# Causal three-tap convolution by four half-width products for each pair of times, in a language-model tower kernel

## The chip, the cores and the metric

The kernel runs on one core of a Trainium2 chip. The metric is the time of one execution on the device, in microseconds (us). An engine is called by its short name: PE is TensorE's matmul stream (PEld its weight loads), DVE is VectorE, ACT is ScalarE, POOL is GpSimd, SP is SyncE, which only issues DMAs here.

## The reference, cut to what matters

32 sequences of 512 tokens go through an embedding stage, an attention stage and a feed-forward stage. The embedding stage, which the change touches, is

```python
x = emb_table[sequences] * jnp.sqrt(128.) + positional_encoding(512, 128)
x = jnp.transpose(x, (0, 2, 1))                       # (B, 128 channels, 512 times)
xc = conv1d(pad(x, 2 on the left), conv_w)  + conv_b  # 3 taps, 128 -> 128 channels
y0 = concat([x,  einsum('bjt,jk->bkt', softmax(x,  axis=1), spos0)], axis=1)
y1 = concat([xc, einsum('bjt,jk->bkt', softmax(xc, axis=1), spos1)], axis=1)
h = concat([y0, y1], axis=1)                          # (B, 512, 512)
h = h + attention(layernorm(h))
h = h + layernorm(h) @ ternary(w_ffn).T + bias
```

So the convolution is out[t] = w0 x[t-2] + w1 x[t-1] + w2 x[t] + b, each w a 128x128 matrix.

## The kernel before, in words

Every float32 matrix product is done as three float16 products: each operand is split into a high half (ACT rounds it, `..._half`) and a rest (DVE or POOL subtracts, `..._rest`), and PE adds hi\*hi, hi\*lo and lo\*hi in float32 in PSUM. That is `split_product`, L574.

The work is a software pipeline over sequences, with one hand-written order of instructions for each engine. `step(b, p)` exists once in each engine's block. It does the attention of sequence b, queries and values of f = b+1, the extensions and the convolution of g = b+2, and the embedding of e = b+3. The prologue, step 0 and the last four steps are written out; the steps from b = 1 on run in a loop of two.

The order on PE in one step (L753): convolution(g) with 9 matmuls of 512 columns, scores of tiles 0 and 1, extension(g, 0), scores 2 and 3, the feed-forward product of b-1 (four tiles of 8 matmuls), queries(f) tiles 0 to 2, extension(g, 1), queries tile 3, attend(b) in four tiles, values(f) in four tiles. Scores, queries, attend and values take 12 matmuls a tile. All share eight PSUM banks: five for the products (`mm`), three (`fr`) for the convolution, the extensions and transposes. Before queries(f) tile 0 PE waits until the softmax exponential of score tile 3 has been taken, as both use the same bank (`prob_ready`, L772); extension(g, 0) overwrites `fr[0]` and waits for `h_conv_ready` (L598).

The order on ACT in one step (L1016): store_conv(g), the four score_exp and prob_half, query_half, ln1 work, n_half, then for each tile of the second layernorm: ln2_guess, ln2_normalise, n2_half. Between tile 1 and tile 2 stands store_x(e), L867: it copies the transposed embedding `x_t` to `x_hi` (L870) and to `h` (L873). The value_half of f come after it (L1068 to L1074).

The order on DVE in one step (L1369): wait for h_conv_ready, turn_conv(g) (L1107), embed(e) (L1088), score_shift(b, 0) (L1206), channel work of e, score_shift 1 to 3 with softmax work between, add_ffn, the row terms and query_rest, ln1, then add_attention(b, j), ln2_stats and ln2_scale for each tile j. Between ln2_stats of tile 2 and add_attention of tile 3 stands x_rest(e), L1155, which makes `x_lo` for the next step's convolution. Then value_rest(f, 0), ln2_scale(b, 3), value_rest 1 to 3.

POOL (L518) does add_ffn_bias, p_rest, sel_rest, gathers, add_attention_bias (L495: four operations, after the output of the sequence before has been stored), then n_rest(g, 0 to 2), n2_rest(b, 0), n_rest(g, 3), n2_rest(b, 1 to 3). SP (L367) issues every DMA transpose, the two-way spills of x and of the convolution, and the stores, one after another: transposes of p, of the selections, spill_x, stores, move_x, stores, and so on.

Of the kernel before, what the change touches and what calls it, by code (L numbers as in the profile page):

```python
# [14 lines left out]
P = 128  # L15
# [4 lines left out]
TAPS = 3  # L20
LN_EPS = 1e-5
# [26 lines left out]
def lm_tower(nc, ids, emb, pos, conv_w, conv_b, spos0, spos1, w_qkv, b_qkv, w_out_t, b_out, w_ffn_t, b_ffn, out):  # L48
# [6 lines left out]
    with ctx:  # L55
# [24 lines left out]
        b_wide = sb("b_wide", [P, 2, NT, P])  # L80
# [8 lines left out]
        attn_bias = sb("attn_bias", [P, T])  # L89
# [19 lines left out]
        x_hi = sb("x_hi", [P, PAD + T], F16)  # L109
        x_lo = sb("x_lo", [P, PAD + T], F16)  # L110
        h = [sb(f"h{p}", [P, NT, T]) for p in range(2)]
# [34 lines left out]
        below = pt_hi  # L146
        ln_eps = sb("ln_eps", [P, 1])
# [45 lines left out]
        x_split = sem("x_split")  # L193
# [5 lines left out]
        conv_ready = sem("conv_ready")  # L199
        h_conv_ready = sem("h_conv_ready")  # L200
# [52 lines left out]
        def _(sp):  # L253
# [187 lines left out]
        def _(pool):  # L441
            nc.gpsimd.memset(ident[:, :], 0.0).then_inc(ident_zeroed, 1)
            nc.gpsimd.memset(x_hi[:, 0:PAD], 0.0).then_inc(pads_zeroed, 1)
            nc.gpsimd.memset(x_lo[:, 0:PAD], 0.0).then_inc(pads_zeroed, 1)
# [128 lines left out]
        def _(pe):  # L573
# [7 lines left out]
            def convolution(g):  # L581
                pe.wait_ge(x_split, g + 1)
                if not early(g, 1):
                    pe.wait_ge(h_ext_ready, 2 * g)
                for k in range(TAPS):
                    nc.tensor.matmul(fr[0][:, :], conv_w_hi[:, k, :], x_hi[:, k:k + T], start=(k == 0), stop=False)  # L586
                    nc.tensor.matmul(fr[0][:, :], conv_w_hi[:, k, :], x_lo[:, k:k + T], start=False, stop=False)  # L587
                    last = nc.tensor.matmul(fr[0][:, :], conv_w_lo[:, k, :], x_hi[:, k:k + T],  # L588
                                            start=False, stop=(k == TAPS - 1))
                last.then_inc(conv_ready, 1)  # L590
# [80 lines left out]
            pe.wait_ge(pads_zeroed, 2)  # L671
# [6 lines left out]
            pe.wait_ge(small_split, 2)  # L678
# [125 lines left out]

            convolution(2)
            scores(0, 0, 0)
# [48 lines left out]
        def _(act):  # L855
# [19 lines left out]
            def store_conv(g, p):  # L875
                act.wait_ge(conv_ready, g + 1)
                nc.scalar.activation(h[p][:, CONV_BLK, :], fr[0][:, :], ACT.Identity, bias=conv_b_sb[:, :],
                                     scale=1.0 / W_UP).then_inc(h_conv_ready, 1)
# [82 lines left out]
            nc.scalar.activation(conv_w_hi[:, :, :], conv_w_sb[:, :, :], ACT.Copy, scale=W_UP  # L961
# [3 lines left out]
            nc.scalar.activation(x_hi[:, PAD:], fr[1][:, :], ACT.Copy)  # L965
            nc.scalar.activation(h[0][:, X_BLK, :], fr[1][:, :], ACT.Copy).then_inc(h_x_ready, 1)
            channel_exp(0, 0)
            sel_half(0, 0)
            store_conv(0, 0)
# [15 lines left out]
            for j in range(NT):  # L985
                ln1_normalise(0, 0, j)
            merged_half(vo_hi, 2, NT)
            merged_half(vo_hi, 3, NT)
            sel_half(1, 0)
            store_conv(1, 1)  # L990
# [21 lines left out]
            store_x(2, 0)  # L1012
            for j in range(NT):
                value_half(0, j)

            def step(b, p, QV=True, TW=True, FR=True, tiles=range(NT)):  # L1016
                f, g, e = b + 1, b + 2, b + 3
                if TW:
                    store_conv(g, p)
# [45 lines left out]
                n2_half(b, 2)  # L1065
                ln2_guess(b, 3)
# [20 lines left out]
        def _(dve):  # L1087
# [67 lines left out]
            def x_rest(g):  # L1155
# [342 lines left out]
```

## Time and profile before

| | us |
|---|---|
| median of 3 runs | 1721.55 (1719.18 to 1723.21) |
| the profiled execution | 1720.22 |
| its span | 1718.2 |
| PE busy in it | 1700.6 |
| DVE busy | 1243.5 |
| ACT busy | 906.3 |
| POOL busy | 985.4 |

The span is what the profiler shows between the first and the last instruction; the execution is 2.0 us longer. PE's 32 convolutions start 51.58 to 51.59 us apart from the fourth on. Matmuls are pipelined, so their recorded durations (379 ns for 512 columns) overlap; their cadence is the distance of their starts. A line number names the line of the kernel before.

### The profile page before, as it was taken

What the parts mean: (1) busy time and instruction counts of PE and PEld (TensorE: products, weight loads), DVE (VectorE), ACT (ScalarE), POOL (GpSimd) and SP (SyncE); (2) the same over time, 40 slices, a digit from 0 to 9 for tenths busy, and PEclk for the clock granted to TensorE, in tenths of its full rate; (3) what the DMA queues carried; (4) which work ended last, traced back from release to release, by engine and by line L of the source; (5) the groups of instructions that cost most, each with busy time, mean ns of one, the idle gap of its engine ahead of it and who ended that gap; (6) DMA issues with size and microseconds to landing.
All of it is one profiled execution on the core that took longest, in us unless ns stands there. A gap on an engine that the chain in (4) does not pass through costs nothing.

```text
span 1718.2 us, 28771 instructions
## 1 busy us (share of the span) xinstructions
PE 1700.6 (99%) x7802; PEld 773.2 (45%) x7802; DVE 1243.5 (72%) x2974; ACT 906.3 (53%) x1771; POOL 985.4 (57%) x869
## 2 busy tenths in 40 slices
PE   8989999999999999999999999999999999999999
PEld 4434444444444444444444444444444444444444
DVE  5777776677777677776777776777777787776655
ACT  4455465555565555465555565555565555565533
POOL 3455655565656565656565656565656565655444
PEclk9999999999999999999999999999999999999999
DMA  5245545445544445444445444445445445544434
GB/s 187 56 93 123 112 106 124 117 122 122 116 101 122 119 116 128 112 108 122 111 121 128 115 105 121 114 121 126 115 102 124 117 117 128 109 110 112 94 83 108
DMA packets 552500, 197.06 MB, mean 115 GB/s; under 512 B 491536, under 2 KB 523280, under 8 KB 552464
## 3 DMA queue, kind: packets, MB, share of 16 engines
q1 hardware_dynamic: 548368, 188.24, 45.6%
q0 software_dynamic: 4096, 8.40, 2.3%
q8 instruction: 16, 0.26, 0.1%
q14 instruction: 20, 0.16, 0.0%
HBM read 30.81 MB, written 49.55 MB: 47 GB/s over the span
## 4 chain that ended last, share of the span: by engine, by line
PE 96%; DVE 1%; DMA 1%; ACT 1%; issue 0%; SPq 0%; POOL 0%; DVEq 0%; POOLq 0%
PE mm L576 25%; PE mm L577 25%; PE mm L578 25%; PE mm L649 6%; PE mm L650 6%; PE fr L586 1%; PE fr L587 1%; PE fr L588 1%; PE mm L657 1%; PE fr L603 1%; PE mm L665 1%; PE fr L605 1%; PE fr L604 1%; PE mm L730 0%; DMA pt_lo<-w_sb 0%
## 5 line engine op out<-in xcount | busy, mean ns | idle before, releaser
L492 POOL TENSOR_TENSOR n_lo<-w_sb,n_hi 128x512 f16<-128x512 f32 x128 | 149.0, 1164 | 223.7 <-ACT n_hi L930 223.3
L485 POOL TENSOR_TENSOR w_sb<-w_sb 128x512 f16<-128x512 f32 x128 | 156.2, 1220 | 209.4 <-ACT w_sb L952 207.6
L934 ACT ACTIVATE q_hi<-mm,q_bias 128x512 f16<-128x512 f32 x128 | 87.7, 687 | 240.7 <-PE mm L578 240.7
L945 ACT ACTIVATE w_sb<-mm,s_bias 128x512 f32<-128x512 f32 x128 | 87.7, 685 | 219.9 <-DVE s_bias L1216 219.9
L576 PE MATMUL mm<-vo_hi,nt_hi 128*128 128x512 f16 x512 | 194.1, 379 | 1.6 <-DVE q_lo L1197 1.6
L576 PE MATMUL mm<-nt_hi,m_hi 128*128 128x512 f16 x512 | 194.6, 380 | 0.0
L577 PE MATMUL mm<-nt_lo,m_hi 128*128 128x512 f16 x512 | 194.6, 380 | 0.0
L578 PE MATMUL mm<-nt_hi,m_lo 128*128 128x512 f16 x512 | 194.5, 380 | 0.0
L576 PE MATMUL mm<-v_hi,pt_hi 128*128 128x512 f16 x512 | 194.1, 379 | 0.4 <-DMA pt_lo<-w_sb 0.4
L577 PE MATMUL mm<-vo_lo,nt_hi 128*128 128x512 f16 x512 | 194.0, 379 | 0.0
L578 PE MATMUL mm<-vo_hi,nt_lo 128*128 128x512 f16 x512 | 194.0, 379 | 0.0
L576 PE MATMUL mm<-nt_hi,q_hi 128*128 128x512 f16 x512 | 194.0, 379 | 0.0
L577 PE MATMUL mm<-nt_lo,q_hi 128*128 128x512 f16 x512 | 194.0, 379 | 0.0
L578 PE MATMUL mm<-nt_hi,q_lo 128*128 128x512 f16 x512 | 194.0, 379 | 0.0
L577 PE MATMUL mm<-v_lo,pt_hi 128*128 128x512 f16 x512 | 194.0, 379 | 0.0
L578 PE MATMUL mm<-v_hi,pt_lo 128*128 128x512 f16 x512 | 194.0, 379 | 0.0
L650 PE MATMUL mm<-tern,n2t_lo 128*128 128x512 f16 x496 | 188.0, 379 | 0.0
L649 PE MATMUL mm<-tern,n2t_hi 128*128 128x512 f16 x496 | 188.0, 379 | 0.0
L462 POOL DMA_INDIRECT gathered_sb<-in_emb,idx x128 | 136.5, 1066 | 58.6 <-issue 32.6
L1203 DVE TENSOR_TENSOR v_lo<-mm,v_hi 128x512 f16<-128x512 f32 x128 | 82.5, 685 | 114.5 <-ACT v_hi L939 114.5
L1197 DVE SCALAR_TENSOR_TENSOR q_lo<-mm,q_bias,q_hi 128x512 f16<-128x512 f32 x128 | 95.1, 748 | 83.6 <-ACT q_hi L934 82.9
L478 POOL TENSOR_TENSOR n_lo<-n,n_hi 128x512 f16<-128x512 f32 x124 | 141.4, 1162 | 22.4 <-ACT n_hi L917 22.1
(149 smaller groups left out, 3366.9 us busy)
## 6 DMA issues: line engine op xcount, KB each, us to landing
out_h<-res SPq DMA_DIRECT2D x64, 256.0 KB, 2.6
out_h<-w_sb SPq DMA_DIRECT2D x64, 256.0 KB, 2.6
x_turn<-x_blk SPq DMA_DIRECT2D x31, 256.0 KB, 2.6
x_t<-x_turn SPq DMA_DIRECT2D x124, 64.0 KB
conv_turn<-conv_blk SPq DMA_DIRECT2D x30, 256.0 KB, 2.4
conv_t<-conv_turn SPq DMA_DIRECT2D x120, 64.0 KB, 1.9
w_sb<-in_w_qkv SPq DMA_DIRECT2D x8, 256.0 KB, 4.3
gathered_sb<-in_emb,idx POOLq DMA_INDIRECT x128
```

Source lines behind the costliest of these rows:

```text
L462: nc.gpsimd.indirect_dma_start(out=gathered_sb[:, c, :], out_offset=None, in_=emb, in_offset=bass.IndirectOffsetOnAxis(ap=idx[:, c:c + 1], ...
L478: nc.gpsimd.tensor_tensor(out=n_lo[:, j, :], in0=n[:, j, :], in1=n_hi[:, j, :], op=ALU.subtract).then_inc(n_split, 1)
L485: nc.gpsimd.tensor_tensor(out=p_lo[:, j, :], in0=prob[:, j, :], in1=p_hi[:, j, :], op=ALU.subtract).then_inc(p_split, 1)
L492: nc.gpsimd.tensor_tensor(out=n2_lo[:, j, :], in0=n2[:, j, :], in1=n2_hi[:, j, :], op=ALU.subtract).then_inc(n2_split, 1)
L576: nc.tensor.matmul(dst[:, :], a_hi(c), b_hi(c), start=(c == 0), stop=False)
L577: nc.tensor.matmul(dst[:, :], a_hi(c), b_lo(c), start=False, stop=False)
L578: last = nc.tensor.matmul(dst[:, :], a_lo(c), b_hi(c), start=False, stop=(c == NT - 1))
L649: nc.tensor.matmul(dst[:, :], t_hi[:, c, half(j)], tern[:, c, :], start=(c == 0), stop=False)
L650: last = nc.tensor.matmul(dst[:, :], t_lo[:, c, half(j)], tern[:, c, :], start=False, stop=(c == NT - 1))
L934: nc.scalar.activation(q_hi[:, j, :], mm[QUERY_BANK[j]][:, :], ACT.Identity, bias=q_bias[:, j:j + 1]).then_inc(q_high, 1)
L945: nc.scalar.activation(prob[:, j, :], mm[SCORE_BANK[j]][:, :], ACT.Exp, bias=s_bias[:, j:j + 1], scale=SCALE, accum_out=p_sum[:, j:j + 1]) ...
L1197: nc.vector.scalar_tensor_tensor(out=q_lo[:, j, :], in0=mm[QUERY_BANK[j]][:, :], scalar=q_bias[:, j:j + 1], in1=q_hi[:, j, :], op0=ALU.add ...
```

## The change

The output for an even time and the one after it come from four products of 256 columns (one for each pair of times) in place of three of 512. With a = x[t-2], b = x[t-1], c = x[t], d = x[t+1]: out[t] = w0 (a-c) + (w0+w1+w2)(b+c)/2 + (w0+w2-w1)(c-b)/2 and out[t+1] = -w2 (b-d) + (w0+w1+w2)(b+c)/2 - (w0+w2-w1)(c-b)/2. PE does 12 matmuls of 256 columns in place of 9 of 512. DVE makes the four operands of each sequence from `h` (form_pairs), ACT rounds them (pair_half, 1024 elements a partition), DVE takes the rest (pair_rest), and after PE ACT makes two signed copies of the last product with the bias (conv_side) and DVE adds everything up into `h` (join_conv). The operands now come from `h`, so `x_hi`, `x_lo` and their two operations go. store_conv goes as well. Some setup tensors share space with others.

```diff
 def move_x(e):                      # SP
-    sp.wait_ge(x_split, e)
-    settle()
...
 def convolution(g):                 # PE
-    pe.wait_ge(x_split, g + 1)
+    pe.wait_ge(pair_split, g + 1)
     if not early(g, 1):
         pe.wait_ge(h_ext_ready, 2 * g)
-    for k in range(TAPS):
-        nc.tensor.matmul(fr[0][:, :], conv_w_hi[:, k, :], x_hi[:, k:k + T], start=(k == 0), stop=False)
-        nc.tensor.matmul(fr[0][:, :], conv_w_hi[:, k, :], x_lo[:, k:k + T], start=False, stop=False)
-        last = nc.tensor.matmul(fr[0][:, :], conv_w_lo[:, k, :], x_hi[:, k:k + T], ...)
+        pe.wait_ge(softpos_step[1], SOFTPOS_STEPS * g - 3)
+    for u in range(4):
+        dst = fr[u // 2][:, (u % 2) * HALF:(u % 2 + 1) * HALF]
+        nc.tensor.matmul(dst, conv_u_hi[:, u, :], pair_hi[:, u, :], start=True, stop=False)
+        nc.tensor.matmul(dst, conv_u_hi[:, u, :], pair_lo[:, u, :], start=False, stop=False)
+        last = nc.tensor.matmul(dst, conv_u_lo[:, u, :], pair_hi[:, u, :], start=False, stop=True)
     last.then_inc(conv_ready, 1)
...
 def store_x(g, p):                  # ACT
     act.wait_ge(x_moved, 64 * g)
-    act.wait_ge(conv_ready, g)
-    nc.scalar.activation(rows(x_hi[:, PAD:]), moved_rows(), ACT.Copy)
...
-def store_conv(g, p):
-    act.wait_ge(conv_ready, g + 1)
-    nc.scalar.activation(h[p][:, CONV_BLK, :], fr[0][:, :], ACT.Identity, bias=conv_b_sb[:, :], ...)
+def pair_half(g):                   # ACT
+    act.wait_ge(pair_ready, 3 * g + 3)
+    if not early(g, 1):
+        act.wait_ge(conv_ready, g)
+    nc.scalar.activation(pair_hi[:, :, :], pair[:, :, :], ACT.Copy).then_inc(pair_high, 1)
+
+def conv_side(g):                   # ACT
+    act.wait_ge(conv_ready, g + 1)
+    if not early(g, 1):
+        act.wait_ge(join_ready, g)
+    for e in range(2):
+        nc.scalar.activation(side[:, e, :], fr[1][:, HALF:], ACT.Identity, bias=conv_b_sb[:, :],
+                             scale=(1.0 - 2.0 * e) / W_UP).then_inc(side_ready, 1)
...
 def step(b, p, ...):                # ACT
     if TW:
-        store_conv(g, p)
+        conv_side(g)
...
     ln2_normalise(b, p, 2)
     n2_half(b, 2)
+    if FR:
+        pair_half(e)
     ln2_guess(b, 3)
...
-def x_rest(g):                      # DVE
-    dve.wait_ge(h_x_ready, g + 1)
-    nc.vector.tensor_tensor(out=rows(x_lo[:, PAD:]), in0=moved_rows(), in1=rows(x_hi[:, PAD:]), ...)
+def form_pairs(g, p):               # DVE
+    dve.wait_ge(h_x_ready, g + 1)
+    if not early(g, 1):
+        dve.wait_ge(pair_high, g)
+    x = h_pad[p]
+    nc.vector.tensor_tensor(out=pair[:, 0:2, :].rearrange("p e i -> p i e"),
+                            in0=x[:, 0:T].rearrange("p (i e) -> p i e", e=2),
+                            in1=x[:, PAD:PAD + T].rearrange("p (i e) -> p i e", e=2), op=ALU.subtract)
+    at_odd = x[:, 1:1 + T].rearrange("p (i e) -> p e i", e=2)
+    nc.vector.tensor_tensor(out=pair[:, 2, :], in0=at_odd[:, 0, :], in1=at_odd[:, 1, :], op=ALU.add)
+    nc.vector.tensor_tensor(out=pair[:, 3, :], in0=at_odd[:, 1, :], in1=at_odd[:, 0, :], op=ALU.subtract)
+
+def pair_rest(g):                   # DVE
+    dve.wait_ge(pair_high, g + 1)
+    if not early(g, 1):
+        dve.wait_ge(conv_ready, g)
+    nc.vector.tensor_tensor(out=pair_lo[:, :, :], in0=pair[:, :, :], in1=pair_hi[:, :, :],
+                            op=ALU.subtract).then_inc(pair_split, 1)
+
+def join_conv(g, p):                # DVE
+    dve.wait_ge(side_ready, 2 * g + 2)
+    nc.vector.scalar_tensor_tensor(out=join[:, :, :],
+                                   in0=fr[1][:, 0:HALF].unsqueeze(1).to_broadcast([P, 2, HALF]),
+                                   scalar=1.0 / W_UP, in1=side[:, :, :], ...).then_inc(join_ready, 1)
+    dve.wait_ge(join_ready, g + 1)
+    nc.vector.scalar_tensor_tensor(out=h[p][:, CONV_BLK, :].rearrange("p (i e) -> p i e", e=2),
+                                   in0=fr[0][:, :].rearrange("p (e i) -> p i e", e=2), scalar=1.0 / W_UP,
+                                   in1=join[:, :, :].rearrange("p e i -> p i e"), ...).then_inc(h_conv_ready, 1)
+    dve.wait_ge(h_conv_ready, g + 1)
...
 def step(b, p, ...):                # DVE
     if TW:
-        dve.wait_ge(h_conv_ready, g + 1)
+        join_conv(g, p)
         turn_conv(g, p)
...
     ln2_stats(b, p, 2)
     if FR:
-        x_rest(e)
+        form_pairs(e, 1 - p)
     add_attention(b, p, 3)
     ln2_scale(b, 2)
     ln2_stats(b, p, 3)
+    if FR:
+        pair_rest(e)
     if QV:
         value_rest(f, 0)
```

In the prologue three small operations make the sums of the taps, the tap weights are rounded in three pieces, the calls stand at corresponding places, and convolution(2) stands behind scores(0, 0, 0) and no longer ahead of it.

## Rows read from the trace of the kernel before

**Rows 1.** The page: busy time of PE, and its granted clock in 40 slices.

```profile
PE 1700.6 (99%) x7802; PEld 773.2 (45%) x7802; DVE 1243.5 (72%) x2974; ACT 906.3 (53%) x1771; POOL 985.4 (57%) x869
...
PEclk9999999999999999999999999999999999999999
```

**Rows 2.** Waits of PE: for whom, us in total, times, longest.

```profile
PE fr L603 <- DMA sel_t_lo<-sel_n_lo: 7.3, 1, 7.3
```

**Rows 3.** Timeline of PE (start, duration): one convolution, what follows it, and the next.

```profile
805.85 0.38 PE L586 MATMUL fr<-x_hi,conv_w_hi 128*128 128x512 f16 x1
...
807.79 0.38 PE L576 MATMUL mm<-nt_hi,q_hi 128*128 128x512 f16 x1
...
857.43 0.38 PE L586 MATMUL fr<-x_hi,conv_w_hi 128*128 128x512 f16 x1
```

**Rows 4.** Groups by line: form, count, busy us and mean ns, idle before.

```profile
L1226 DVE SCALAR_TENSOR_TENSOR res<-mm,p_rcp,res 128x512 f32<-128x512 f32 x64 | 47.7, 745 | 24.5 <-PE mm L578 22.3 <-POOL w_sb L502 1.1
...
L1157 DVE TENSOR_TENSOR x_lo<-x_t,x_hi 128x512 f16<-128x512 f32 x31 | 25.1, 811 | 71.7 <-ACT h L873 71.7
...
L710 PE MATMUL fr<-b_qkv_sb,w_sb 128*128 128x1 f32 x32 | 3.8, 240 | 0.0
...
L1274 DVE SCALAR_TENSOR_TENSOR spos_lo<-spos_sb,spos_hi 128x256 f16<-128x256 f32 x1 | 0.4, 416 | 0.0
L963 ACT ACTIVATE spos_hi<-spos_sb 128x256 f16<-128x256 f32 x1 | 0.4, 400 | 0.0
```

**Rows 5.** Timeline of DVE over the boundary of two steps (convolutions at 1012.20, 1063.78).

```profile
1056.65 0.75 DVE L1226 SCALAR_TENSOR_TENSOR res<-mm,p_rcp,res 128x512 f32<-128x512 f32 x1
...
1064.30 1.89 DVE L1203 TENSOR_TENSOR v_lo<-mm,v_hi 128x512 f16<-128x512 f32 x3 [2.03 <-ACT v_hi L939]
1066.76 0.71 DVE L1110 STREAM_TRANSPOSE conv_blk<-h 128x512 uint32<-128x512 uint32 x1 [0.58 <-ACT h L877]
1067.40 0.65 DVE L1096 SCALAR_TENSOR_TENSOR xe<-gathered_sb,pos_sb 128x512 f32<-128x512 f32 x1
1068.61 0.69 DVE L1211 TENSOR_REDUCE s_max<-mm 128x1 f32<-128x512 f32 x1 [0.56 <-PE mm L578]
```

**Rows 6.** Timeline of ACT over the same boundary, and its last exponential.

```profile
1054.86 0.63 ACT L870 ACTIVATE x_hi<-x_t 128x512 f16<-128x512 f32 x1
1055.39 0.61 ACT L873 ACTIVATE h<-x_t 128x512 f32<-128x512 f32 x1
1058.30 0.81 ACT L923 ACTIVATE w_sb<-res,rstd 128x512 f32<-128x512 f32 x1 [2.29 <-DVE rstd L1249]
1059.14 0.63 ACT L930 ACTIVATE n_hi<-w_sb 128x512 f16<-128x512 f32 x1
...
1062.30 0.81 ACT L923 ACTIVATE w_sb<-res,rstd 128x512 f32<-128x512 f32 x1 [1.63 <-DVE rstd L1249]
...
1079.78 0.69 ACT L945 ACTIVATE w_sb<-mm,s_bias 128x512 f32<-128x512 f32 x1
```

**Rows 7.** Timeline of PE's first query matmul in the step that begins at 1063.78.

```profile
1083.64 0.38 PE L576 MATMUL mm<-nt_hi,m_hi 128*128 128x512 f16 x1
```

**Rows 8.** Timeline of SP's queue in that step: the third transpose of p_hi.

```profile
1078.89 1.19 SPq L326 DMA_TRANSPOSE pt_hi<-w_sb  x1
```

**Rows 9.** Timeline of POOL in that step: attention bias, then the rests.

```profile
1095.01 4.95 POOL L502 TENSOR_TENSOR res<-h,attn_bias 128x512 f32<-128x512 f32 x4 [4.97 <-DMA out_h<-res]
1101.32 3.39 POOL L478 TENSOR_TENSOR n_lo<-n,n_hi 128x512 f16<-128x512 f32 x3 [1.36 <-ACT n_hi L917]
1104.68 1.16 POOL L492 TENSOR_TENSOR n_lo<-w_sb,n_hi 128x512 f16<-128x512 f32 x1
```

**Rows 10.** Timeline of POOL and DVE in two other steps, where they overlap.

```profile
281.66 1.15 POOL L492 TENSOR_TENSOR n_lo<-w_sb,n_hi 128x512 f16<-128x512 f32 x1
...
282.24 1.12 DVE L1157 TENSOR_TENSOR x_lo<-x_t,x_hi 128x512 f16<-128x512 f32 x1 [2.23 <-ACT h L873]
...
630.70 1.19 DVE L1177 SCALAR_TENSOR_TENSOR rstd<-rstd 128x4 f32<-128x4 f32 x1
```

More of the change, by code:

```diff
@@ L20 @@
 TAPS = 3
+HALF = T // 2
 LN_EPS = 1e-5
@@ L108, in lm_tower @@
         sel_t_lo = [sb(f"sel_t_lo{w}", [P, NT, P], F16) for w in range(2)]
-        x_hi = sb("x_hi", [P, PAD + T], F16)
-        x_lo = sb("x_lo", [P, PAD + T], F16)
-        h = [sb(f"h{p}", [P, NT, T]) for p in range(2)]
+        h_pad = [sb(f"h{p}", [P, PAD + NT * T]) for p in range(2)]
+        h = [t[:, PAD:].rearrange("p (j t) -> p j t", j=NT) for t in h_pad]
+        pair = sb("pair", [P, 4, HALF])
+        pair_hi = sb("pair_hi", [P, 4, HALF], F16)
+        pair_lo = sb("pair_lo", [P, 4, HALF], F16)
+        side = sb("side", [P, 2, HALF])
+        join = sb("join", [P, 2, HALF])
         res = [sb("res0", [P, NT, T]), w_sb[:, 2 * NT:3 * NT, :]]
@@ L964, in _ @@
             act.wait_ge(first_x_turned, 1)
-            nc.scalar.activation(x_hi[:, PAD:], fr[1][:, :], ACT.Copy)
             nc.scalar.activation(h[0][:, X_BLK, :], fr[1][:, :], ACT.Copy).then_inc(h_x_ready, 1)
+            pair_half(0)
             channel_exp(0, 0)
             sel_half(0, 0)
-            store_conv(0, 0)
+            conv_side(0)
             merged_half(m_hi, 0, 0)
@@ L986, in _ @@
                 ln1_normalise(0, 0, j)
+            pair_half(1)
             merged_half(vo_hi, 2, NT)
@@ L989, in _ @@
             sel_half(1, 0)
-            store_conv(1, 1)
+            conv_side(1)
             for j in range(NT):
@@ L1012, in _ @@
             store_x(2, 0)
+            pair_half(2)
             for j in range(NT):
@@ L1264, in _ @@
             dve.wait_ge(tower_loaded, 80)
+            nc.vector.tensor_tensor(out=taps[:, 0, :], in0=conv_w_sb[:, 0, :], in1=conv_w_sb[:, 2, :], op=ALU.add
+                                    ).then_inc(taps_step, 1)
+            dve.wait_ge(taps_step, 1)
+            nc.vector.tensor_tensor(out=taps[:, 1, :], in0=taps[:, 0, :], in1=conv_w_sb[:, 1, :], op=ALU.add
+                                    ).then_inc(taps_step, 1)
+            nc.vector.tensor_tensor(out=taps[:, 2, :], in0=taps[:, 0, :], in1=conv_w_sb[:, 1, :], op=ALU.subtract
+                                    ).then_inc(taps_step, 1)
             for part in range(2):
@@ L1278, in _ @@
             channel_shift(0, 0)
-            dve.wait_ge(h_x_ready, 1)
-            nc.vector.tensor_tensor(out=x_lo[:, PAD:], in0=fr[1][:, :], in1=x_hi[:, PAD:],
-                                    op=ALU.subtract).then_inc(x_split, 1)
+            form_pairs(0, 0)
+            pair_rest(0)
             channel_softmax(0, 0)
             ln1_stats(0, X_BLK)
-            dve.wait_ge(h_conv_ready, 1)
+            join_conv(0, 0)
             ln1_stats(0, CONV_BLK)
@@ L1304, in _ @@
             ln1_finish_stats(0)
-            x_rest(1)
             ln1_scale(0)
+            form_pairs(1, 1)
             merged_rest(vo_lo, vo_hi, 1, NT)
+            pair_rest(1)
             channel_softmax(1, 0)
@@ L1318, in _ @@
                                         in1=nt_hi[0][:, :, half(j)], op=ALU.subtract).then_inc(first_nt_split, 1)
+            join_conv(1, 1)
             dve.wait_ge(bias_mm_ready, 1)
@@ L1322, in _ @@
             embed(2)
-            dve.wait_ge(h_conv_ready, 2)
             ln1_stats(1, X_BLK)
@@ L1356, in _ @@
             ln1_scale(1)
-            x_rest(2)
+            form_pairs(2, 0)
+            pair_rest(2)
+            value_rest(0, 0)
             dve.wait_ge(tern_step, 3)
@@ L1360, in _ @@
                                     ).then_inc(tern_step, 1)
-            value_rest(0, 0)
             dve.wait_ge(tern_step, 4)
```

63 lines of the change are left out of this document (41 added, 22 removed).

## The prediction

> **What bounds the kernel now.** The busy table comes first: PE is busy for 99% of the span at a granted clock in its upper tenth, which is the 2.4 GHz level [rows 1]. PE's waits come next: beside the start, the one that counts is 7.3 us, once, in step 0 [rows 2]. Then the cadence: a convolution's nine matmuls take 807.79 - 805.85 = 1.94 us, 0.216 us each, and the next convolution starts 51.58 us after the first [rows 3]. A step has 239 matmuls of 512 columns (9 + 48 + 3 + 32 + 48 + 3 + 48 + 48), and 239 x 0.216 = 51.6. In the loop PE never waits, so shorter work on PE is worth its full length, as long as all that feeds PE keeps up. The other views (timelines of DVE, ACT, SP and POOL over one step boundary) are read for how much room there is.
>
> **PE's part.** Nine matmuls go, 1.94 us. Twelve of 256 columns come. No row shows an f16 matmul of 256 columns. Below it can't be under half of 0.216 (0.108), as the columns are streamed at that rate; above it can't be over 0.216. The matmuls of one column in f32 are nearly all weight load, and 32 of their records keep PE busy for 3.8 us, 0.12 each at most [rows 4], so a weight load alone costs no more than about that. I take 0.110, the row nearest to it being the cadence of 0.216 halved: 1.31 us a convolution, 0.63 us less. Over 32 convolutions that is 20 us, the most that there is to gain. A step that PE sets would last 51.59 - 0.63 = 50.95 us.
>
> **What comes to the other engines.** I count from the start of a convolution on PE, in the step from 1012.20 to 1063.78.
>
> ACT: x_hi's copy goes, which moves the copy to h 0.53 us earlier (1055.39 - 1054.86) [rows 6]. pair_half comes, 1024 elements: between one operation of 512 (0.63) and two (1.26); from 0.40 for 256 [rows 4] and 0.63 for 512 the slope gives 1.05. The two half-width copies of conv_side take about 0.8 in place of 0.69.
>
> DVE: x_rest goes (0.69). form_pairs comes: one operation of 512 and two of 256, 0.61 + 0.34 + 0.34 = 1.3 us spacing if nothing disturbs them (0.69 and 0.42 long, less 0.08 of overlap between neighbours) [rows 4]. pair_rest: 1024 elements, between 0.69 and 1.38, by slope 1.22. join_conv: two like L1226, 0.75 each [rows 4], the second waiting for the first. In sum some 3.3 us more on DVE in each step where DVE is idle for some 15 (1718.2 - 1243.5 over 32 steps) [rows 1]. That looks like cover, but the idle time lies in other places.
>
> SP: one wait fewer ahead of move_x, and it had long been fulfilled; no DMA is added or moved. I cost it at nothing. POOL gets nothing in the loop. In the prologue three small operations and smaller weight pieces stand where DVE and ACT wait for loads and gathers anyway: nothing, with 1 us as the other end.
>
> **The chain across the boundary.** Let x be the start of add_attention of tile 3, 1056.65 in the trace [rows 5]. Before: ln2_normalise of tile 2 at x + 1.65, n2_half at x + 2.49, ln2_normalise of tile 3 at x + 5.65 [rows 6], the three value_rests end at x + 9.54, turn_conv, embed, and score_shift 0 at x + 11.96 [rows 5]. After: pair_half is put behind n2_half and runs from x + 3.02 to x + 4.07; DVE waits for it in pair_rest, x + 4.1 to x + 5.4, and only then value_rest 0 and ln2_scale of tile 3. Tile 3's normalise comes at x + 6.93, the value_rests end at x + 10.8, join_conv at x + 12.3, turn_conv and embed follow (0.64 and 0.65 to 1.2), and score_shift 0 starts at x + 14.2. Behind it DVE is dense, so everything keeps this distance: the fourth exponential ends 11.86 after score_shift 0 (1079.78 + 0.69 - 1068.61) [rows 5, 6], at x + 26.1. PE needs it before the first query matmul, 19.86 after the convolution's start [rows 7], now 19.22. So PE is not held up only if x + 26.15 <= 50.95 + 19.22, that is **x <= 44.0**. Before, x was 44.45 here, and the same need was met with 3 us to spare. The nearer needs (pair_rest's end x + 5.45 against 50.95; h_conv_ready x + 12.35 against extension(g, 0)) allow x up to 45.5 and 45.1.
>
> **What x becomes.** Undisturbed, form_pairs starts when h is copied: 1055.39 + 0.61 - 1012.20 = 43.80 before, less 0.53 and 0.63, so 42.65; x = 43.95, just in time. But POOL is working at that moment. Its phase follows from the same chain: the third transpose of p starts 10.28 after score_shift 0, and the attention bias 16.12 after that [rows 8, 9], through SP's queue and the landing of the stores. With x + 14.2 and a step that lasts 50.95 + (x - 44.0), the bias starts at about 33.6 in every step, whatever x is. It lasts 4.9; three n_rest end at 41.9, and three more operations follow to 45.3, 1.12 apart [rows 9]. form_pairs at 42.65 falls right into them.
>
> What that costs: an x_rest that began at 282.24 while a POOL operation ran to 282.81 took 1.12 us and not 0.69, and a DVE operation of four elements took 1.19 us beside the attention bias [rows 10]; each of those has two inputs in SBUF, while L1226, with one input in PSUM, takes 0.745 throughout [rows 4]. So each of the three operations of form_pairs waits for the POOL operation under way, and POOL comes in between: 0.0 to 1.1 for the first and, while POOL has work, about 0.9 (its 1.15 less the overlap of neighbours) for the second and for the third. Below, none waits: x = 43.95. Above, all three wait in full: x = 46.8. With the bias at 33.2 to 34.3 I find 45.85 to 46.8; I take x = 45.9, the low end, because the phase is that of a chain with many links.
>
> The Trainium skill (SBUF — State Buffer, section "SBUF: two separate sides") describes this as an exclusive lock between GpSimd and a VectorE operation with two SBUF inputs, held for the whole instruction, where the loser blocks fully. Taken alone it would let the three additions cost up to 4.7 us, an estimate from POOL's 1.15 each; reckoned without it they cost 1.3 us, and the change would bring nearly its full 20 us. The rows of this case agree with a block and have POOL and VectorE take turns, which is what my number uses.
>
> **The sum.** x = 45.9 holds PE up by 1.9 us a step: 50.95 + 1.9 = 52.85, 1.26 more than before, in the 28 steps that form pairs for a next one: +35 us. Step 0, where PE already waits for a chain through x_rest and the value_rests, gets longer by some of 1.2 (pair_rest), 1.05 (pair_half) and 1.5 (join): +3. The convolutions outside give 3 x 0.63: -2. From 1720.2 for the profiled execution that is 1756; the median of the runs lies 1.3 above it: **1757 us**. With x from 45.1 to 46.8 this case spans 1735 to 1778.
>
> **Rivals.** (1) Faster: form_pairs finds POOL idle, or two of my links are half a microsecond too long. For it: the undisturbed x of 43.95 meets 44.0, and DVE's idle share is 28%. Against: the rows that put POOL there. Then PE stays the bound, 1721.5 - 20 + 1 = 1702. The decisive point is the length of form_pairs: under 1.4 us. Chance 0.21. (2) The ring of SP, stores, attention bias and n_rest holds the step: from n_lo's first transpose SP is dense for some 28.7 us to the third p_hi, then 16.1 to the bias and 6.2 back to n_lo, 51.0 in all, against 50.95 wanted. It gives 51.0 to 51.3 a step, 1704 to 1713. Chance 0.08. (3) One wait behind POOL, x = 44.6: the stall of 0.6 eats the gain, 1722. Chance 0.10, half of it within the bound of no change. (4) The change doesn't shorten the convolution, since a matmul of 256 columns takes as long as one of 512: +0.65 a step, 1742. Nothing speaks for it but that no row shows one. Chance 0.03. The forecast keeps 0.58.
>
> **How the numbers follow.** About 0.2% (3.4 us) is what a measurement of this kernel can tell from no change. Faster: (1), (2) and a little of (3), 0.31. Same: 0.05. Slower: the forecast, (4) and the rest of (3), 0.64. The range must reach into both: 1701 to 1772 leaves out the upper end of the forecast's own span and the best of (1).
>
> **What the profile of the changed kernel would show.** Right: convolutions on PE start some 52.8 us apart; a convolution's twelve matmuls are 0.108 to 0.11 apart; form_pairs takes over 2.5 us, its second and third operations recorded far above 0.42; PE waits before the first query matmul for an exponential, and perhaps before the convolution for pair_rest; the granted clock stays at the upper level. Wrong: steps of 51 us with no waits of PE (rival 1), or with the attention bias later in each step (rival 2), or matmuls 0.2 apart (rival 4). What would make the prediction wrong is one number, the room of the fourth exponential against the first query: it is x <= 44.0 by a chain of some fifteen links.

## The result, and the profile after

The changed kernel is slower by more than the forecast said: 1787.1 us (1785.1 to 1791.8), against 1721.0 for the kernel before on the same chip, a ratio of 1.039 (95% interval 1.037 to 1.041). The forecast was 1757, its range ended at 1772. The profiled execution's span is 1785.1 us, 66.9 more than before.

The page, first three kinds of lines: span, busy time, and the queue that brings instructions (packets, MB, share). The page of before shows 20 such packets.

```profile
span 1785.1 us, 29284 instructions
...
PE 1705.1 (96%) x7898; PEld 780.4 (44%) x7898; DVE 1354.0 (76%) x3139; ACT 922.8 (52%) x1805; POOL 966.0 (54%) x869
...
q14 instruction: 80, 0.66, 0.1%
```

PE's busy share fell from 99% [rows 1] to 96%. The timeline of PE, starts of convolutions (L603), of the scores behind them (L590) and of an extension (L619):

```profile
146.09 0.27 PE L603 MATMUL fr<-pair_hi,conv_u_hi 128*128 128x256 f16 x1
...
306.81 0.27 PE L603 MATMUL fr<-pair_hi,conv_u_hi 128*128 128x256 f16 x1
306.92 0.27 PE L604 MATMUL fr<-pair_lo,conv_u_hi 128*128 128x256 f16 x1
...
308.12 0.38 PE L590 MATMUL mm<-nt_hi,q_hi 128*128 128x512 f16 x1
...
359.02 0.28 PE L603 MATMUL fr<-pair_hi,conv_u_hi 128*128 128x256 f16 x1 [0.36 <-DVE pair_lo L1205]
...
365.30 0.38 PE L592 MATMUL mm<-nt_hi,q_lo 128*128 128x512 f16 x1
368.10 0.38 PE L619 MATMUL fr<-sel_t_hi,spos_hi 128*128 128x512 f16 x1 [2.42 <-DVE h L1215]
...
1646.96 0.27 PE L603 MATMUL fr<-pair_hi,conv_u_hi 128*128 128x256 f16 x1
```

A convolution is 308.12 - 306.81 = 1.31 us where [rows 3] had 1.94: PE's part works. But the 28 steps of the steady part last (1646.96 - 146.09) / 28 = 53.60 us each, against 51.59, and they aren't alike: steps of about 52.1 and about 55.3 take turns. In the longer ones PE waits 2.42 us for `h`, the output of the join. DVE's timeline shows why; the first three rows lead to the join in the shorter step, the others to the join in the longer one (L1287 is add_attention of tile 3, the last two or three rows the value rests and the join):

```profile
300.72 0.74 DVE L1287 SCALAR_TENSOR_TENSOR w_sb<-mm,p_rcp,w_sb 128x512 f32<-128x512 f32 x1
...
309.66 1.89 DVE L1264 TENSOR_TENSOR v_lo<-mm,v_hi 128x512 f16<-128x512 f32 x3 [2.03 <-ACT v_hi L961]
311.46 0.68 DVE L1210 SCALAR_TENSOR_TENSOR join<-fr,side 128x512 f32<-128x512 f32 x1
...
353.36 0.74 DVE L1287 SCALAR_TENSOR_TENSOR res<-mm,p_rcp,res 128x512 f32<-128x512 f32 x1
...
357.45 1.34 DVE L1205 TENSOR_TENSOR pair_lo<-pair,pair_hi 128x1024 f16<-128x1024 f32 x1 [1.67 <-ACT pair_hi L892]
...
362.49 1.89 DVE L1264 TENSOR_TENSOR v_lo<-mm,v_hi 128x512 f16<-128x512 f32 x3 [2.03 <-ACT v_hi L961]
366.54 0.69 DVE L1210 SCALAR_TENSOR_TENSOR join<-fr,side 128x512 f32<-128x512 f32 x1 [2.17 <-issue]
367.26 0.69 DVE L1215 SCALAR_TENSOR_TENSOR h<-fr,join 128x512 f32<-128x512 f32 x1
```

In both steps the value rests end at the same distance behind add_attention 3, 10.8 us (309.66 + 1.89 - 300.72) and 11.0 us (362.49 + 1.89 - 353.36). In the second DVE then stands still for 2.17 us, and "issue" means that it waited for nothing the profile shows. Between the two stands the branch back to the head of the loop, which holds two steps. In DVE's waits this is one row, twelve times 2.2: `join <- issue`, 26.2 us. Before, there was no such row. Together with the 80 packets of the instruction queue, 60 more than before and so five for each of the twelve branches back, it says that DVE's own program was fetched again behind the branch.

The waits of PE (for whom, us in total, times, longest):

```profile
PE fr L619 <- DVE h L1215: 32.6, 14, 3.3
PE fr L619 <- DMA sel_t_lo<-sel_n_lo: 18.1, 12, 7.6
PE mm L590 <- ACT w_sb L967: 10.0, 21, 0.5
PE fr L603 <- DVE pair_lo L1205: 6.8, 8, 2.3
```

And the groups of the operations that form the pairs and add up (count, busy, mean ns, idle before):

```profile
L1191 DVE TENSOR_TENSOR pair<-h 128x512 f32<-128x512 f32 x32 | 49.8, 1557 | 55.7 <-ACT h L886 55.7
...
L1196 DVE TENSOR_TENSOR pair<-h 128x256 f32<-128x256 f32 x32 | 27.0, 844 | 0.0
...
L1210 DVE SCALAR_TENSOR_TENSOR join<-fr,side 128x512 f32<-128x512 f32 x32 | 21.9, 684 | 27.0 <-issue 26.2 <-ACT side L899 0.8
...
L1198 DVE TENSOR_TENSOR pair<-h 128x256 f32<-128x256 f32 x32 | 14.1, 440 | 0.0
```

### The profile page after: what moved, and what is told of

It is laid out like the page before. It is cut to its first block, busy times and chain, and to the rows that moved or that the text cites. A ratio compares the mean times of both kernels' runs of the same rounds, so it can differ in the third digit from the quotient of the medians.

```text
span 1785.1 us, 29284 instructions
## 1 busy us (share of the span) xinstructions
PE 1705.1 (96%) x7898; PEld 780.4 (44%) x7898; DVE 1354.0 (76%) x3139; ACT 922.8 (52%) x1805; POOL 966.0 (54%) x869
## 4 chain that ended last, share of the span: by engine, by line
PE 35%; DVE 25%; issue 13%; ACT 13%; SPq 8%; DMA 3%; DVEq 1%; POOL 1%; ACTq 1%; POOLq 0%
PE mm L590 10%; PE mm L591 10%; PE mm L592 10%; ACT w_sb L945 5%; DVE v_lo L1264 4%; SPq L343 2%; SPq L340 2%; DMA sel_t_lo<-sel_n_lo 2%; ACT pair_hi L892 2%; PE mm L665 2%; PE mm L666 2%; DVE s_max L1272 2%; DVE pair_lo L1205 2%; DVE pair L1196 1%; DVE rstd L1306 1%
## 5 line engine op out<-in xcount | busy, mean ns | idle before, releaser
L506 POOL TENSOR_TENSOR n_lo<-w_sb,n_hi 128x512 f16<-128x512 f32 x128 | 158.3, 1237 | 268.1 <-ACT n_hi L952 268.0
L590 PE MATMUL mm<-nt_hi,m_hi 128*128 128x512 f16 x512 | 194.9, 381 | 10.0 <-ACT w_sb L967 10.0
L590 PE MATMUL mm<-nt_hi,q_hi 128*128 128x512 f16 x512 | 197.6, 386 | 0.0
L590 PE MATMUL mm<-vo_hi,nt_hi 128*128 128x512 f16 x512 | 194.1, 379 | 1.6 <-DVE q_lo L1258 1.6
L590 PE MATMUL mm<-v_hi,pt_hi 128*128 128x512 f16 x512 | 194.0, 379 | 0.0
L945 ACT ACTIVATE w_sb<-res,rstd 128x512 f32<-128x512 f32 x64 | 52.0, 813 | 130.1 <-DVE rstd L1310 130.1
```

Of the source, the lines that this page charges most:

```text
L506: nc.gpsimd.tensor_tensor(out=n2_lo[:, j, :], in0=n2[:, j, :], in1=n2_hi[:, j, :], op=ALU.subtract).then_inc(n2_split, 1)
L590: nc.tensor.matmul(dst[:, :], a_hi(c), b_hi(c), start=(c == 0), stop=False)
L945: nc.scalar.activation(n2[:, j, :], res[p][:, j, :], ACT.Identity, bias=rstd2[:, 4, j:j + 1], scale=rstd2[:, 3, j:j + 1]).then_inc(n2_read ...
```

## The experiments

Three questions were asked: what is the shorter convolution worth by itself, what makes DVE stand still, and what do the pairs cost on DVE. Line numbers are those of each kernel.

**PE alone.** The kernel before, with its matmuls of 512 columns replaced by twelve of 256:

```diff
-for k in range(TAPS):               # 9 products of 512 columns
+for u in range(4):                  # 12 of 256
+    k, s = u % 2, (u // 2) * (T // 2)
```

> The kernel before with only TensorE's convolution changed to twelve products of 256 columns (half by half, two of the three taps; the third tap is left out); everything of the other engines stays. If the 0.63 us that the shorter convolution gives up is a gain of the step as the prediction took it, steps go from 51.59 to about 50.96 us and the kernel to 1701 to 1704 us, ratio 0.988 to 0.990. If another wait ends last right behind it (a ring of stores and bias, the selection rows' DMA), it stays at 1710 to 1721 us.

1704.7 us, ratio 0.990 (0.989 to 0.992), just above the first answer's 1701 to 1704. The steps last 50.95 to 50.96 us but for two, so nothing else held them; convolution 3, the last ahead of the steady part, starts 2.9 us later than before (138.11 against 135.22). Of the 20 us, 16 can be had. The rival with a second wait right behind is out.

**DVE's loop body moved.** The changed kernel with idle instructions on DVE ahead of everything:

```diff
+for i in range(64):
+    nc.vector.memset(junk[:, i:i + 1], 0.0)
 dve.wait_ge(consts_ready, 3)
```

> The changed kernel with 64 one-column memsets on VectorE ahead of its first wait, so that the loop body is placed 64 instructions later in VectorE's program; nothing in the loop is different. Theory A (the extra time is an instruction refetch where VectorE branches back): the 2.4 us in which VectorE stands still behind each branch goes, h's convolution rows are ready about 2.4 us sooner in every second step, the steps become alike at 52.3 to 53.2 us, the kernel takes 1750 to 1772 us, and the instruction queue moves nothing in the loop. Rival B (the long steps come from the two steps' own orders, the branch is a coincidence): steps still alternate 52.1 and 55.3 us, 1787 us within 3.

Both theories missed: 1817.1 us, ratio 1.056 (1.054 to 1.057). Nothing in the loop had changed, only where it lies. Its DVE timeline has a second stall:

```profile
477.43 0.69 DVE L1210 SCALAR_TENSOR_TENSOR join<-fr,side 128x512 f32<-128x512 f32 x1 [2.52 <-issue]
479.95 0.69 DVE L1215 SCALAR_TENSOR_TENSOR h<-fr,join 128x512 f32<-128x512 f32 x1 [1.82 <-issue]
```

The same idea on the kernel before, with 32 of them:

> The kernel before with 32 one-column memsets on VectorE ahead of its first wait: its loop body then lies at instructions 229 to 527 of VectorE's program in place of 197 to 495, as the changed kernel's lies at 220 to 528. Theory A: VectorE stands still for 2 to 3 us behind each of the loop's branches, the instruction queue shows packets in the loop, and as the first scores' rows of h were ready 2 us ahead of TensorE in that kernel, the time goes up by less than 13 x 2.4 = 31 us: 1722 to 1750 us. Rival B (no refetch): 1721 us within 3, no packets in the loop.

1722.0 us, ratio 1.001, 20 packets: no refetch. The places named in that expectation were a count of the source's operations and were wrong; those in the table below are the compiled program's. Next came the size: seven waits of DVE fewer in each step, each on something that a later or earlier wait also covers,

```diff
-                dve.wait_ge(pair_high, g)          # form_pairs; pair_rest: conv_ready
-                dve.wait_ge(ln1_step, at + 8)      # ln1_scale
-                dve.wait_ge(ln2_step, at + 2)      # ln2_scale, four times
```

> The changed kernel with seven waits of VectorE fewer in each step, all on things that another wait already covers; no computing operation is left out or moved. The run with the memsets showed that the loop's place in the program isn't what counts (1817 us, stalls behind two instructions after the branch). Theory C: what counts is the size of VectorE's loop body. With its waits it is 488 instructions before and 508 after, and some register arithmetic on top; here it is 494. If the size is it, the instruction queue moves nothing in the loop, the 2.4 us ahead of the join's first operation go, and the time is 1745 to 1770 us. Rival D (the stall belongs to the branch or to the join's wait, whatever the size): 1780 to 1790 us, packets as in the changed kernel.

1760.7 us, ratio 1.023 (1.022 to 1.025), 20 packets, no row with "issue" in DVE's waits. It looked like the size. The reverse, on the kernel before, once with waits and once with operations:

```diff
+for _ in range(16): dve.wait_ge(consts_ready, 3)              # first of the two kernels
+for i in range(12): nc.vector.memset(junk[:, i:i + 1], 0.0)   # second
```

> The kernel before with 16 more waits on VectorE at the head of each step, all on a semaphore that was satisfied long ago, so that its loop body has 520 instructions with its waits in place of 488. Theory C: the instruction queue shows some 4 to 5 packets per turn of the loop and VectorE stands still for 2 to 3 us behind each branch; TensorE then waits on h in some steps, as the slack ahead of the first scores was about 2 us: 1722 to 1760 us. Rival D: no packets, 1719 to 1728 us.

> The kernel before with twelve one-column memsets on VectorE at the head of each step; nothing is left out. With its waits counted as instructions the loop body grows from 488 to 512, and with the register arithmetic it is longer than the changed kernel's. The run with satisfied constant waits didn't bring the refetch, so either such waits don't take a place of their own in VectorE's program or size isn't the cause. Theory C (size of the body in real instructions): the instruction queue shows packets in the loop and VectorE stands still for 2 to 3 us behind the branch in every second step, beside some 0.8 us per step for the memsets themselves; this kernel had slack there, so the time goes up by less than 13 x 3 us: 1724 to 1760 us. Rival D (the wait or the join behind the branch): no packets, 1719 to 1730 us.

1720.9 and 1721.6 us, 20 packets each. Bodies longer than the changed kernel's brought no refetch: size alone fell too. What was left was the place again, counted in the compiled program, where register arithmetic and some waits take places of their own (64 bytes each; 80 packets with 0.66 MB are 128 instructions each). The second stall in the run with 64 memsets marks a border: the join (L1210) is instruction 334 of the compiled program there, the wait behind it 335 and `h` of L1215 336. I take 335 as the border. Three kernels tested that:

> The changed kernel with 96 one-column memsets ahead of VectorE's first wait (the run with 64 of them was slower, 1817 us). Counted in VectorE's compiled program, the loop body is instructions 267 to 598 in the changed kernel (packets in the loop), 331 to 662 with 64 memsets (packets, and a second stall at instruction 335), 255 to 570 with the fewer waits, 236 to 553, 268 to 585, 245 to 578 and 249 to 590 in the kernel before with none, 32 memsets, more waits and more memsets (none with packets). All of it fits Theory E: the program is fetched in pieces of 128 instructions that begin at 207, 335, 463, 591 and so on, and a loop body that lies in three of them stays, one that lies in four is fetched again on each turn. Here it is 363 to 694, three pieces. Theory E: no packets in the loop, no stall behind the branch, 1755 to 1766 us as with the fewer waits. If size alone or the waits count: packets, 1787 us or more.

> The kernel before with 64 one-column memsets ahead of VectorE's first wait: the loop body lies at 300 to 617, in four pieces, where 32 memsets left it in three (1722 us). Theory E: the instruction queue shows 4 to 5 packets per turn of the loop, VectorE stands still for about 2 us behind the branch, and the time goes up by what the slack of some 2 us does not cover, on 13 turns: 1722 to 1755 us. If it is something of the changed kernel's code instead: no packets, 1720 to 1724 us.

> The changed kernel with the seven waits fewer (1760.7 us, no packets), and 32 one-column memsets ahead of VectorE's first wait: the loop body moves from 255 to 570 to 287 to 602, into four pieces. Theory E: packets and the stall come back, 1780 to 1800 us. If the missing waits were what helped: 1757 to 1765 us.

1759.5 us (ratio 1.023) with 22 packets, 1720.7 us (ratio 1.000) with 80 packets, and 1785.3 us (ratio 1.038) with 80. The packets and the stalls came out as Theory E says all three times. The time did in the first and the third; the kernel before was forecast at 1722 to 1755 us with the refetch and didn't get slower at all. The unit was then tested against a rule of the Trainium skill, named in the expectation:

```diff
+for i in range(168): nc.vector.memset(junk[:, i:i + 1], 0.0)
```

> The changed kernel with 168 one-column memsets ahead of VectorE's first wait: the loop body is instructions 435 to 766 of VectorE's program. Counted in pieces of 128 from 335, it lies in four (335, 463, 591, 719); counted in pages of 256 that begin at 335 and 591, it lies in two. All runs so far fit both counts. Theory E (three pieces stay, four don't): packets in the loop and the stall are back, 1783 to 1815 us. Theory F (the Trainium skill, Runtime: NRT & Kernel Launch, section Instruction fetch mechanics: a branch to a target outside the two pages of 256 instructions at hand is fetched again): no packets in the loop, 1755 to 1764 us.

1783.6 us, ratio 1.037 (1.035 to 1.039), 82 packets, 28.6 us of `join <- issue`: Theory E again. The kernels of this question in one table; "pieces" counts those of 128 instructions with borders at 207, 335, 463, 591 and 719 in which the loop body lies.

| kernel | loop body, instructions | pieces | packets | us |
|---|---|---|---|---|
| before | 236 to 553 | 3 | 20 | 1721 |
| before, 16 waits a step more | 245 to 578 | 3 | 20 | 1720.9 |
| before, 12 memsets a step more | 249 to 590 | 3 | 20 | 1721.6 |
| before, moved by 32 | 268 to 585 | 3 | 20 | 1722.0 |
| before, moved by 64 | 300 to 617 | 4 | 80 | 1720.7 |
| changed, fewer waits | 255 to 570 | 3 | 20 | 1760.7 |
| changed, fewer waits, moved by 32 | 287 to 602 | 4 | 80 | 1785.3 |
| **changed** | 267 to 598 | 4 | 80 | 1787.1 |
| changed, moved by 64 | 331 to 662 | 4 | 81 | 1817.1 |
| changed, moved by 96 | 363 to 694 | 3 | 22 | 1759.5 |
| changed, moved by 168 | 435 to 766 | 4 | 82 | 1783.6 |

The changed kernel's body reaches eight instructions into a fourth piece. The kernels further down fit as well: those with the fewer waits (bodies from 255 or 256 to 570 or 571) have 20 or 21 packets, the one with 64 memsets and another order (331 to 662) has 81. The places of the borders were found from the seven kernels run before the one moved by 96, and tested with that one and the three after it.

Of the kernel before moved by 64, the page, DVE's timeline behind the branch, and PE's waits:

```profile
q14 instruction: 80, 0.66, 0.1%
```

```profile
345.99 0.71 DVE L1110 STREAM_TRANSPOSE conv_blk<-h 128x512 uint32<-128x512 uint32 x1 [2.54 <-issue]
```

```profile
PE fr L603 <- DMA sel_t_lo<-sel_n_lo: 7.3, 2, 7.0
```

DVE stands still there just as long (2.54 us, twelve times, 30.0 us in all), and the time doesn't change at all: no wait of PE grew by more than 0.2 us. In the kernel before, ACT wrote `h` of the convolution, and what DVE does behind the branch had room. In the changed kernel the first thing behind the branch is the join, and PE's extension waits for it. So the refetch costs the changed kernel 28 us (1787.1 against 1759.5) and would have cost the old one nothing.

The Trainium skill (Runtime: NRT & Kernel Launch, section "Instruction fetch mechanics") says that a taken branch whose target lies outside the present window of two pages (16 KiB, 256 instructions each) forces a fetch of the target's page before execution can go on. The stall and the packets agree. The size doesn't: with a window of two pages of 256 the kernel moved by 168 (435 to 766, borders 335 and 591) would have been free of it, and it has 82 packets. No other placing of borders 256 apart fits all eleven kernels either. The measurement decides: packets of 128 instructions, three of them stay.

**What the pairs cost.** The changed kernel with fewer waits, and the three operations on two columns each:

```diff
-                nc.vector.tensor_tensor(out=pair[:, 0:2, :]..., in0=x[:, 0:T]..., in1=x[:, PAD:PAD + T]..., ...)
+                nc.vector.tensor_tensor(out=pair[:, 0, 0:2], in0=x[:, 0:2], in1=x[:, 2:4], op=ALU.subtract)
```

> The run with seven waits fewer, and the three operations that form the pairs shrunk to two columns each (what they leave out: the pair values; the rest reads zeros). They still read two operands from SBUF and stand at the same place. If it is the turn at the port behind GpSimd's burst that delays add_attention 3, the three small ones still wait for it, and the step is shorter by the operations' own time at most where they run free: 1735 to 1765 us. If the delay is their own work (about 2.7 us), they cost nothing and add_attention 3 comes at 43 to 44 us: 1702 to 1720 us.

1720.7 us, ratio 1.000 (0.999 to 1.000), far below the first answer and just above the second; a step is 51.35 us on the mean. So most of the price hangs on the operations' own length, 40 us of it (1760.7 - 1720.7), but the timeline shows both at work (the first three rows from one step, the others from another):

```profile
600.15 0.87 DVE L1190 TENSOR_TENSOR pair<-h 128x2 f32<-128x2 f32 x1 [1.74 <-ACT h L887]
600.95 0.15 DVE L1192 TENSOR_TENSOR pair<-h 128x2 f32<-128x2 f32 x1
601.02 0.15 DVE L1194 TENSOR_TENSOR pair<-h 128x2 f32<-128x2 f32 x1
...
752.64 1.16 POOL L493 TENSOR_TENSOR n_lo<-n,n_hi 128x512 f16<-128x512 f32 x1
753.21 0.61 DVE L1190 TENSOR_TENSOR pair<-h 128x2 f32<-128x2 f32 x1 [1.74 <-ACT h L887]
...
753.75 1.19 DVE L1192 TENSOR_TENSOR pair<-h 128x2 f32<-128x2 f32 x1
753.76 1.16 POOL L507 TENSOR_TENSOR n_lo<-w_sb,n_hi 128x512 f16<-128x512 f32 x1
754.86 0.15 DVE L1194 TENSOR_TENSOR pair<-h 128x2 f32<-128x2 f32 x1
```

A two-column operation takes 0.15 us when nothing disturbs it, and 0.61 and 1.19 when a POOL operation is under way: it ends when POOL's ends (752.64 + 1.16 = 753.80 and 753.76 + 1.16 = 754.92). That is the block the forecast reckoned with, shown without the operation's own work. Add_attention of tile 3 starts 43.5 to 45.4 us into the step, 44.4 on the mean.

**The order.** On DVE the pairs were put behind add_attention 3 and tile 3's statistics, and ln2_scale of tile 3, which had stood behind value_rest 0, ahead of pair_rest. On ACT the guess for tile 3 was put ahead of pair_half. The edit on DVE:

```diff
-                if FR: form_pairs(e, 1 - p)
                 add_attention(b, p, 3)
                 ln2_scale(b, 2)
                 ln2_stats(b, p, 3)
+                if FR: form_pairs(e, 1 - p)
+                ln2_scale(b, 3)
                 if FR: pair_rest(e)
                 if QV: value_rest(f, 0)
-                ln2_scale(b, 3)
```

With the 64 memsets, and so with the refetch; then with the fewer waits and without it; then the same with ACT's old order:

> The changed kernel with the 64 memsets and another order on two engines: on VectorE the three operations that form the pairs come behind add_attention 3 and the statistics of tile 3 in place of ahead of them, on ScalarE the guess for tile 3 comes ahead of the high halves of the pairs. If the turn of VectorE and GpSimd at the SBUF port ahead of add_attention 3 is what delays x by 1.5 us and the chain behind it, x comes at 43.8 to 45 us into the step, TensorE meets no wait on h's convolution rows, and the kernel takes 1702 to 1725 us. If only the sum of VectorE's work counts, it stays within 5 us of the run with the memsets alone.

> Both edits together: the pairs formed behind add_attention 3 and the statistics of tile 3, ScalarE's guess for tile 3 ahead of the pairs' high halves, and the seven waits fewer. The run with that order and the refetch took 1745.7 us, with 51 us of VectorE's idle time behind the branch. If both effects are what they look like: 1702 to 1718 us, faster than the kernel before. If the order's gain came only through hiding the refetch: 1735 to 1750 us.

> The reordered kernel with the fewer waits (1713.0 us) with ScalarE's order put back: the pairs' high halves ahead of the guess for tile 3. If VectorE's order alone brings x from 46.8 to 40.9 us, the time stays at 1711 to 1718 us. If ScalarE's order is needed too (ScalarE would stand at the pairs until 46.4 us, the scale of tile 3 comes 2 us later, and with it pair_rest and the values' rests), the join comes late and the time is 1725 to 1750 us.

1745.7 us (ratio 1.014); 1713.0 us (ratio 0.995, interval 0.994 to 0.996); 1712.0 us (0.995, 0.994 to 0.996). The first lay 20 us above its range, since its body was moved by 64 and still refetched. The second is faster than the kernel before, by half a per cent; ACT's order does nothing. What of the gain belongs to the pairs' new place and what to ln2_scale's, no run separates. DVE's timeline of the second, in the step that begins at 659.41:

```profile
700.31 0.72 DVE L1282 SCALAR_TENSOR_TENSOR w_sb<-mm,p_rcp,w_sb 128x512 f32<-128x512 f32 x1
...
703.23 1.04 DVE L1189 TENSOR_TENSOR pair<-h 128x512 f32<-128x512 f32 x1
704.11 0.41 DVE L1194 TENSOR_TENSOR pair<-h 128x256 f32<-128x256 f32 x1
704.44 1.38 DVE L1196 TENSOR_TENSOR pair<-h 128x256 f32<-128x256 f32 x1
...
706.95 1.22 DVE L1201 TENSOR_TENSOR pair_lo<-pair,pair_hi 128x1024 f16<-128x1024 f32 x1 [0.25 <-ACT pair_hi L892]
```

Add_attention 3 now starts 40.90 us into the step: it needn't wait for `h` (703.23) any more. The pairs run in time that DVE had spent waiting. They end 2.2 us ahead of the next convolution (710.37), and the steps are 50.95 us but for one of 51.76, the time of PE's matmuls alone. They still meet POOL: the third operation lasts 1.38 us, and POOL's n2_rest of tile 2 runs from 704.08 to 705.53. But no operation that PE needs soon stands behind them.

**The part ahead of the loop.** Pairs of sequence 1 and their high halves one place earlier, convolution 2 one block of scores later:

> The reordered kernel with the fewer waits, and in the part ahead of the loop: pairs of sequence 1 formed ahead of the layer norm's statistics of sequence 0, their high halves ahead of its normalisation, and TensorE's convolution 2 one block of scores later. The loop stays at 50.95 us a step. The kernel reached convolution 3 at 149.1 us where the kernel before was there at 134.9; TensorE waited 5.1 us on pairs and 3.3 us on h there. If those waits are what the prologue lost, half or more of them goes and with it a part of the stretch at half clock: 1702 to 1709 us. If the layer norm's later end holds the next stage instead: 1711 to 1718 us.

1710.3 us, ratio 0.994 (0.993 to 0.995), the fastest of those that leave nothing out, between its two answers (1702 to 1709 and 1711 to 1718). Convolution 3 now starts at 144.23, 4.8 us earlier than in the profile without this edit, yet 9.0 later than in the kernel before.

## Why the prediction went wrong, and where it held

Where the 66.9 us of span are: conv 3 starts 146.09 - 135.22 = 10.9 us later, 28 steps bring 56.4, the end gives back 0.4. The kernel moved by 96, which differs in the refetch alone, splits the middle term. Its timeline of PE, and the waits of PE:

```profile
145.65 0.27 PE L603 MATMUL fr<-pair_hi,conv_u_hi 128*128 128x256 f16 x1
...
304.69 0.27 PE L603 MATMUL fr<-pair_hi,conv_u_hi 128*128 128x256 f16 x1
...
324.35 0.39 PE L590 MATMUL mm<-nt_hi,m_hi 128*128 128x512 f16 x1 [0.27 <-ACT w_sb L967]
...
385.69 0.39 PE L619 MATMUL fr<-sel_t_hi,spos_hi 128*128 128x512 f16 x1 [1.09 <-DMA sel_t_lo<-sel_n_lo]
...
1618.71 0.27 PE L603 MATMUL fr<-pair_hi,conv_u_hi 128*128 128x256 f16 x1
```

```profile
PE fr L619 <- DMA sel_t_lo<-sel_n_lo: 22.4, 18, 7.4
PE mm L590 <- ACT w_sb L967: 13.8, 27, 0.6
PE fr L603 <- DVE pair_lo L1205: 9.4, 13, 2.3
```

And its pairs with add_attention 3 behind them, in the step that begins at 304.69:

```profile
347.88 1.47 DVE L1191 TENSOR_TENSOR pair<-h 128x512 f32<-128x512 f32 x1 [1.74 <-ACT h L886]
349.20 1.33 DVE L1196 TENSOR_TENSOR pair<-h 128x256 f32<-128x256 f32 x1
350.45 0.41 DVE L1198 TENSOR_TENSOR pair<-h 128x256 f32<-128x256 f32 x1
350.79 0.74 DVE L1287 SCALAR_TENSOR_TENSOR res<-mm,p_rcp,res 128x512 f32<-128x512 f32 x1
```

(1618.71 - 145.65) / 28 = 52.61 us a step: 28.6 us more than with the steps of before come from the chain on DVE, net of what the shorter convolutions save, and 56.4 - 28.6 = 27.8 from the refetch. The medians say the same: 1787.1 - 1759.5 = 27.6.

- **PE's part** held: 1.31 us a convolution, 0.109 a matmul.
- **What comes to DVE and ACT** held in its sizes: pair_hi 1.04 us (1.05 forecast), pair_lo 1.33 (1.22), the join's two 0.68 and 0.69 (0.75 each).
- **Form_pairs and POOL** held in kind and in the sum: 1.56 + 0.84 + 0.44 = 2.84 us, forecast over 2.5, by waits behind POOL's operations. One of the signs failed: the third operation was to be far above 0.42 and hardly waits (0.44). The runs show the rule of [rows 10] for operations of two columns as well, which agrees with the exclusive lock of the Trainium skill (SBUF — State Buffer, section "SBUF: two separate sides").
- **x and the step** came out near without the refetch, in part by luck. A step is 52.61 us, forecast 52.85, so the steps bring 28.6 us and not 35. Add_attention 3 starts 46.0 to 47.5 us into its step, 46.8 on the mean (46.1 in the rows above, one of the earliest), forecast 45.9. But by then PE has itself waited in the step, on the mean 0.8 us for the exponential and 0.5 for the selection; without that, by my estimate, x would be about 45.5. The wait for the fourth exponential is there, and smaller than forecast: the first query matmul starts 20.0 us into the step on the mean, 0.8 behind 19.22, where the sum had 1.9. What filled it up are waits that the sum left out. From convolution 3 on, PE waits 15.0 us in 17 waits for the selection's DMA, some 29 us into the step, 13.8 in 27 for the exponential and 4.6 in 10 for pair_rest. In DVE's order all three stand behind x. (The forecast's upper end of 1778 is mis-added too: x = 46.8 by its own sum gives 1783.)
- **The step that failed** is the sum: its list of what the change adds to DVE's path has no entry for DVE's own program, so that term stood at nothing without a reason. "join_conv at x + 12.3" has 2.2 us more ahead of it on every turn of the loop, and that is 27.8 us of the 30 by which the forecast missed. The two other misses cancel in part: step 0 took some 10 us more than its sum, the steady steps 6.4 less. That the kernel moved by 96 takes 1759.5 us, so close to 1757, is therefore luck as well.
- **Step 0** was mis-sized: +3, less 2 outside, was forecast, and 10.9 are lost ahead of conv 3 (8.6 to 12.6 in the profiles of the kernels with the same part ahead of the loop). PE's waits there name pairs (4.8 us, three times) and `h` (3.3 and 1.2), for which PE didn't wait before. In the windows up to conv 3 PE stands idle for 146.09 - 122.39 = 23.7 us, before for 135.22 - 121.30 = 13.9: so 9.8 of the 10.9 us are waiting, and 1.1 are left for the clock, which is lower, less the shorter convolutions. The windows of the changed kernel (columns: PE, PEld, DVE, ACT, POOL busy, clock, DMA share, GB/s):

```profile
0.00:45.00 45.00, 35.21 (x106) 16.52 (x107) 28.41 (x63) 17.73 (x32) 14.67 (x26) 1.00 0.55 178
45.00:65.00 20.00, 19.66 (x85) 13.44 (x84) 16.93 (x29) 6.15 (x12) 1.16 (x1) 0.74 0.07 13
```

  The same windows of before have PE busy for 40.3 us, and a clock of 0.91 in the second, against 35.2 and 0.74. The edit of the prologue got 2 to 3 us back in the median.

The rivals: (1), 1702, is out for this change, since form_pairs takes 2.84 us and not under 1.4; the reordered kernels approach its time because add_attention 3 no longer stands behind the pairs. (2), the ring through SP, doesn't hold a step of 50.95. (3), a wait of 0.6 us, is near the run with two-column operations alone (51.35 a step). (4) is out.

## What to carry to other kernels

Every instruction added to an engine's loop also moves and lengthens its program. On DVE here, a loop body that needed one piece of the program more than stays on the chip was fetched again on each turn: look for packets of the instruction queue inside the loop and for "issue" ahead of the first operation behind the branch. Whether that costs time depends on who stands first behind the branch, so don't put there what the bounding engine waits for, and compare a change only after moving its loop body to a good place. And an operation with both inputs in SBUF goes where its engine waits anyway, behind the operation that others need, not ahead of it.

## What the runs showed of the hardware that was not expected

- A loop body on DVE in three pieces of 128 instructions stays, one in four pieces is fetched again, five packets for each turn. DVE then stands still for 2.2 to 2.5 us on the mean behind the branch, and for 1.6 more where a border lies four instructions behind the branch's target (1817.1 us, against 1787.1).
- The same loop moved by 32 instructions differs by 25 to 58 us: 1760.7 and 1785.3, 1759.5 and 1817.1.
